# Leaving the always-empty eightieth block out of a routed expert stage

**Profile.** One profiled execution on the slowest core, in us unless ns is written; L12 is line 12 of the kernel. 1 busy time (PEld: TensorE's weight loads), 2 busy tenths in 40 slices (PEclk: granted clock), 3 DMA queues, 4 the chain that ended last, 5 costly groups with the idle time before them and its releaser, 6 DMA issues.

```text
span 522.8 us, 10090 instructions
## 1 busy us (share of the span) xinstructions
PE 514.4 (98%) x3492; PEld 470.5 (90%) x3493; DVE 403.6 (77%) x839; ACT 280.9 (54%) x467; POOL 173.8 (33%) x162
## 2 busy tenths in 40 slices
PE   8999999999999999999999999999999999999997
PEld 7798988878889999999999888989989898989897
DVE  5889457898887686767775378996987869697996
ACT  4777775246655464555554448273735536272652
POOL 0001021111005777777750432524060705133410
PEclk9999999999999999999999999999999999999999
DMA  8927275101113655886585710622062202112111
GB/s 310 398 103 276 87 294 221 61 31 47 46 60 112 195 181 182 245 292 192 177 151 149 251 41 15 219 66 86 21 206 77 82 30 71 52 39 82 42 51 61
DMA packets 29888, 69.29 MB, mean 133 GB/s; under 512 B 5008, under 2 KB 9488, under 8 KB 28816
## 3 DMA queue, kind: packets, MB, share of 16 engines
q1 hardware_dynamic: 22496, 49.68, 26.2%
q0 software_dynamic: 6912, 18.88, 13.6%
q10 hardware_dynamic: 432, 0.09, 0.1%
HBM read 41.37 MB, written 27.26 MB: 131 GB/s over the span
## 4 chain that ended last, share of the span: by engine, by line
PE 86%; DVE 6%; ACT 3%; issue 2%; DMA 1%; POOL 0%; SPq 0%; POOLq 0%; DVEq 0%
PE ps L732 52%; PE ps L939 11%; PE ps L738 8%; PE ps L869 7%; PE ps L971 6%; PE ps L824 1%; DVE probs_f L1570 1%; DMA stage_gu<-in_shared 1%; PE ps L833 1%; DVE acc L1346 1%; ACT probs_f L1240 1%; ACT xn L1075 1%; DMA blk_x<-rows,row 1%; PE ps L886 1%; POOL blk_x L699 0%
## 5 line engine op out<-in xcount | busy, mean ns | idle before, releaser
L719 POOL DMA_INDIRECT rows_y<-ytab,slot x64 | 75.9, 1186 | 135.9 <-DVE acc L1585 120.0
L699 POOL DMA_INDIRECT blk_x<-rows,row x80 | 83.5, 1044 | 58.9 <-DVE row L1450 31.5
L732 PE MATMUL ps<-vv,pT 128*128 128x258 f32 x768 | 97.6, 284 | 0.0
L732 PEld LDWEIGHTS ps<-vv,pT 128*128 128x128 f32 x768 | 95.1, 189 | 1.0
L732 PE MATMUL ps<-xT,shared_w 128*128 128x512 f32 x384 | 93.0, 394 | 1.6 <-DVE sil L1327 1.4
L732 PEld LDWEIGHTS ps<-xT,shared_w 128*128 128x128 f32 x384 | 70.7, 188 | 17.0 <-issue 2.2
L732 PE MATMUL ps<-qT,xbT_hi 128*128 128x512 f32 x256 | 79.5, 392 | 0.5 <-ACT scored_t L1055 0.3
L939 PE MATMUL ps<-expert_w,blk_xT 128*128 x480 | 66.6, 288 | 0.1
L939 PEld LDWEIGHTS ps<-expert_w,blk_xT 128*128 128x128 f32 x480 | 59.7, 190 | 0.5 <-issue 0.5
L732 PEld LDWEIGHTS ps<-qT,xbT_hi 128*128 128x128 f32 x256 | 46.9, 188 | 10.2 <-DVE vv L1250 0.6
L1240 ACT ACTIVATE probs_f<-probs_f 128x1024 f32<-128x1024 f32 x32 | 33.6, 1049 | 35.4 <-DVE probs_f L1570 35.4
(11 more groups left out here) (163 smaller groups left out, 861.1 us busy)
## 6 DMA issues: line engine op xcount, KB each, us to landing
ytab<-blk_y SPq DMA_DIRECT2D x40, 256.0 KB, 2.9
keys<-xT SPq DMA_DIRECT2D x8, 1024.0 KB, 5.6
stage_e<-in_experts SPq DMA_DIRECT2D x16, 384.0 KB, 3.0
rows<-xn SPq DMA_DIRECT2D x8, 512.0 KB, 3.1
xbT_hi<-keys SPq DMA_DIRECT2D x8, 512.0 KB, 6.0
xbT_lo<-keys SPq DMA_DIRECT2D x8, 512.0 KB, 7.7
out<-acc SPq DMA_DIRECT2D x32, 128.0 KB, 1.7
acc<-in_x SPq DMA_DIRECT2D x7, 512.0 KB, 8.9
```

The costliest lines, as they stand in the source:

```text
L699: e.indirect_dma_start(out=blk_x[:, q, n, :], out_offset=None, in_=rows, in_offset=bass.IndirectOffsetOnAxis(ap=row[:, 2 * b + n:2 * b + n ...
L719: e.indirect_dma_start(out=rows_y[:, r, k, :], out_offset=None, in_=ytab, in_offset=bass.IndirectOffsetOnAxis(ap=slot[:, k, i:i + 1], axis=0),
L732: ins = e.matmul(dst, stationary(p, k), moving(q, k), start=(n == 0), stop=(n == total - 1))
```

**Starting point.**

- median of 3 runs: 525.09 us (524.87 to 525.13)
- the profiled execution: 524.75 us, its span 522.8 us
- PE / PEld busy: 514.4 us (98%) / 470.5 us (90%)
- DVE / ACT / POOL busy: 403.6 us (77%) / 280.9 us (54%) / 173.8 us (33%)
- granted TensorE clock: 9 tenths or more in all 40 slices
- chain that ended last: PE 86%, DVE 6%, ACT 3%, issue 2%, DMA 1%
- block stage, gate and up matmuls (L939): 480, 66.6 us; 11% of the chain
- block stage, down matmuls (L971): 240, 38.5 us; 6% of the chain
- DMA: 69.29 MB, mean 133 GB/s

**Task.**

```python
def _L0_ffn_ref(x, Wg, We_gate, We_up, We_down, Ws_gate, Ws_up, Ws_down, Wsg):   # x is the layernorm of (4, 1024, 256)
    xt = x.reshape(-1, D)                                 # 4096 tokens, D = 256
    gates = jax.nn.softmax(xt @ Wg.T, axis=-1)            # 16 experts
    scores, inds = jax.lax.top_k(gates, TOP_K)            # TOP_K = 2
    scores = scores / jnp.sum(scores, axis=-1, keepdims=True)
    g = jnp.einsum('td,ehd->teh', xt, We_gate)            # hidden size 128
    u = jnp.einsum('td,ehd->teh', xt, We_up)
    h = jax.nn.silu(g) * u
    y_all = jnp.einsum('teh,edh->ted', h, We_down)
    y_sel = jnp.take_along_axis(y_all, inds[:, :, None], axis=1)
    y = jnp.sum(y_sel * scores[:, :, None], axis=1)
    shared = jax.nn.silu(xt @ Ws_gate.T) * (xt @ Ws_up.T) @ Ws_down.T     # hidden size 512
    return (y + jax.nn.sigmoid(xt @ Wsg.T) * shared).reshape(B, S, D)

xn = _layernorm(x, axis=-1)
x = x + _L0_attn_ref(xn, ...) + _L0_ffn_ref(xn, ...)      # attention: 4 sequences of 1024, one head of 256
```

**Patch.**

`USED` is the number of blocks that any routing can fill: 8192 choices plus at most 127 rows of padding for each of 16 experts, over 128, rounded down: 79. In the last pair (39) only the first block is gathered, turned, split, multiplied and copied; the counts that semaphores wait for change with it. The store of the pair from `blk_y` to `ytab` is as large as before (its second half holds what a former pair left there, which no slot points to), and all other pairs are untouched.

```diff
--- before.py
+++ after.py
@@ -33,6 +33,8 @@
 
 BLOCKS = TOPK * TILES + NE
 PAIRS = BLOCKS // 2
+
+USED = (TOPK * TILES * P + NE * (P - 1)) // P
 RC = NE + 2
 RLO = 32
 EPS = 1e-5
@@ -47,6 +49,16 @@
 MIDDLE = TILES * P // 2
 HI, LO = 0, 1
 PASSES = ((HI, HI), (HI, LO), (LO, HI))
+
+
+def used(b):
+
+    return min(2, USED - 2 * b)
+
+
+def used_upto(b):
+
+    return min(2 * (b + 1), USED)
 
 
 def shape_constants():
@@ -653,7 +665,7 @@
                         for s in keys_stored:
                             e.wait_ge(s, 16)
                     elif b == 1:
-                        e.wait_ge(blk_downed, 2 * PAIRS)
+                        e.wait_ge(blk_downed, USED)
                     else:
                         e.wait_ge(scores_made, 2 * KT * (b - 1))
                         e.wait_ge(v_projected, BT * (b - 1))
@@ -695,14 +707,14 @@
                         split_waits(e, NE - 1)
                     if b >= XR:
                         e.wait_ge(blk_turned, b - XR + 1)
-                    for n in range(2):
+                    for n in range(used(b)):
                         e.indirect_dma_start(
                             out=blk_x[:, q, n, :], out_offset=None, in_=rows,
                             in_offset=bass.IndirectOffsetOnAxis(ap=row[:, 2 * b + n:2 * b + n + 1], axis=0),
                             bounds_check=TILES * P - 1, oob_is_err=True).then_inc(blk_loaded[q], 16)
                 elif kind == "ones":
 
-                    e.wait_ge(blk_downed, 2 * PAIRS)
+                    e.wait_ge(blk_downed, USED)
                     for n in range(2):
                         for part, fill in ((HI, 1.0), (LO, 0.0)):
                             e.memset(vv[:, n, part, :, D:VC].bitcast(F32), fill).then_inc(ones_made, 1)
@@ -920,9 +932,9 @@
                     ins.then_inc(rows_mapped, 1)
                 elif kind == "blk_turn":
                     b, q = a[0], a[0] % XR
-                    e.wait_ge(blk_loaded[q], 16 * 2 * (b // XR + 1))
+                    e.wait_ge(blk_loaded[q], 16 * (2 * (b // XR) + used(b)))
                     bank = turn_bank(("blk_turn", b))
-                    turn(ps[:, bank, :], [blk_x[:, q, n, k * P:(k + 1) * P] for n in range(2) for k in range(KD)],
+                    turn(ps[:, bank, :], [blk_x[:, q, n, k * P:(k + 1) * P] for n in range(used(b)) for k in range(KD)],
                          blk_turned)
                 elif kind == "blk_gate_up":
                     b, r = a[0], a[0] % 2
@@ -958,7 +970,7 @@
                         e.wait_ge(blk_hT_lo, b - 1)
                     else:
                         e.wait_ge(shared_added, 4 * NCH)
-                    turn(ps[:, 4 + r, :], [blk_h[:, r, n, :] for n in range(2)], blk_h_turned)
+                    turn(ps[:, 4 + r, :], [blk_h[:, r, n, :] for n in range(used(b))], blk_h_turned)
                 elif kind == "blk_down":
                     b, r = a[0], a[0] % 2
                     e.wait_ge(blk_hT_lo, b + 1)
@@ -1166,28 +1178,31 @@
                         e.wait_ge(up, SJ * NCH)
                     else:
                         e.wait_ge(blk_gu, 2 * (b - 1))
-                    copied(blk_xT[:, r, HI, :], ps[:, r, :], blk_xT_hi)
+                    width = used(b) * KD * P
+                    copied(blk_xT[:, r, HI, 0:width], ps[:, r, 0:width], blk_xT_hi)
                 elif kind == "blk_gate_up":
                     b, r = a[0], a[0] % 2
-                    e.wait_ge(blk_gu, 2 * (b + 1))
+                    e.wait_ge(blk_gu, used_upto(b))
                     if b == 0:
                         e.wait_ge(hT_lo, SJ * NCH)
                     if b >= 2:
                         e.wait_ge(blk_hidden, b - 1)
                     gu = ps[:, 2 + r, :].rearrange("p (n c) -> p n c", n=2)
-                    e.activation(blk_sil[:, r, :, :], gu[:, :, 0:HID], ACT.Silu).then_inc(blk_silu, 1)
+                    e.activation(blk_sil[:, r, 0:used(b), :], gu[:, 0:used(b), 0:HID], ACT.Silu).then_inc(blk_silu, 1)
                 elif kind == "blk_hidden":
                     b, r = a[0], a[0] % 2
                     e.wait_ge(blk_h_turned, b + 1)
                     if b >= 2:
                         e.wait_ge(blk_downed, 2 * (b - 1))
-                    copied(blk_hT[:, r, HI, :], ps[:, 4 + r, 0:2 * P], blk_hT_hi)
+                    width = used(b) * P
+                    copied(blk_hT[:, r, HI, 0:width], ps[:, 4 + r, 0:width], blk_hT_hi)
                 elif kind == "blk_down" and a[0] % 2:
                     b, y = a[0], a[0] % XR
-                    e.wait_ge(blk_downed, 2 * (b + 1))
+                    e.wait_ge(blk_downed, used_upto(b))
                     if b >= XR:
                         e.wait_ge(y_stored[y], 16 * (b // XR))
-                    e.activation(blk_y[:, y, :, :], ps[:, 6 + b % 2, :].rearrange("p (n c) -> p n c", n=2),
+                    e.activation(blk_y[:, y, 0:used(b), :],
+                                 ps[:, 6 + b % 2, :].rearrange("p (n c) -> p n c", n=2)[:, 0:used(b), :],
                                  ACT.Copy).then_inc(y_copied_a, 1)
                 elif kind == "qkv_split":
                     n = a[0]
@@ -1466,14 +1481,15 @@
                 elif kind == "blk_turn":
                     b, r = a[0], a[0] % 2
                     e.wait_ge(blk_xT_hi, b + 1)
-                    remainder(blk_xT[:, r, LO, :], ps[:, r, :], blk_xT[:, r, HI, :], blk_xT_lo)
+                    width = used(b) * KD * P
+                    remainder(blk_xT[:, r, LO, 0:width], ps[:, r, 0:width], blk_xT[:, r, HI, 0:width], blk_xT_lo)
                 elif kind == "blk_gate_up":
                     b, r = a[0], a[0] % 2
                     e.wait_ge(blk_silu, b + 1)
                     if b >= 2:
                         e.wait_ge(blk_h_turned, b - 1)
                     gu = ps[:, 2 + r, :].rearrange("p (n c) -> p n c", n=2)
-                    e.tensor_tensor(blk_h[:, r, :, :], blk_sil[:, r, :, :], gu[:, :, HID:2 * HID],
+                    e.tensor_tensor(blk_h[:, r, 0:used(b), :], blk_sil[:, r, 0:used(b), :], gu[:, 0:used(b), HID:2 * HID],
                                     ALU.mult).then_inc(blk_hidden, 1)
                 elif kind == "bias_in":
 
@@ -1485,13 +1501,15 @@
                 elif kind == "blk_hidden":
                     b, r = a[0], a[0] % 2
                     e.wait_ge(blk_hT_hi, b + 1)
-                    remainder(blk_hT[:, r, LO, :], ps[:, 4 + r, 0:2 * P], blk_hT[:, r, HI, :], blk_hT_lo)
+                    width = used(b) * P
+                    remainder(blk_hT[:, r, LO, 0:width], ps[:, 4 + r, 0:width], blk_hT[:, r, HI, 0:width], blk_hT_lo)
                 elif kind == "blk_down" and a[0] % 2 == 0:
                     b, y = a[0], a[0] % XR
-                    e.wait_ge(blk_downed, 2 * (b + 1))
+                    e.wait_ge(blk_downed, used_upto(b))
                     if b >= XR:
                         e.wait_ge(y_stored[y], 16 * (b // XR))
-                    e.tensor_copy(blk_y[:, y, :, :], ps[:, 6 + b % 2, :].rearrange("p (n c) -> p n c", n=2)).then_inc(
+                    e.tensor_copy(blk_y[:, y, 0:used(b), :],
+                                  ps[:, 6 + b % 2, :].rearrange("p (n c) -> p n c", n=2)[:, 0:used(b), :]).then_inc(
                         y_copied_v, 1)
                 elif kind == "qkv_split":
                     n = a[0]
```

**Estimate beforehand.** The prediction took TensorE to bound the kernel where the change acts: 0.22 + 0.72 + 0.11 + 0.49 = 1.54 us saved, net 1.45, so 525.09 less 1.45 gives 523.65 us as stated, range 523.2 to 524.4.

**After the run.** Change in run time: -0.14%.

The kernel with block 79 left out took 524.68 us (median of 22 runs, 523.82 to 526.28), the kernel before 525.44 us on the same chips (22 runs, 524.35 to 526.44). The ratio is 0.9986, with a 95% interval of 0.998 to 0.9992: faster by 0.14%, or 0.76 us, about half of the forecast 1.45 us. The span of the profiled execution went from 522.8 to 522.4 us.

A forecast was written before the change was run, and what follows sets the result against it.

The forecast's parts named there:

- TensorE bounds the end of the block stage, and all of its removed work is on the chain: End of block stage: the chain of waits is TensorE's matmuls and transposes, so all 1.54 us removed counts.
- The term sizes: Block 79's TensorE work: x transposes 0.22 us, gate and up 0.72, hidden-row transpose 0.11, down matmuls 0.49.
- The tail gives about 0.1 us back: Last pair must still pass ScalarE and VectorE, which could return some of 1.54 us; net 1.4 to 1.5 us.
- the work behind gate and up is covered: Behind gate and up, about 0.94 us of TensorE work remains as cover; narrower silu and product need less.
- The wait before the very last down product: End of block stage: the copy of blk_y stays whole, so the 0.30 us wait may grow by 0.1 or so.
- Behind the stage the gain passes on, as TensorE waits for other engines 0.3 us at the longest: From 286 us on: gain should pass on; TensorE's longest wait is 0.3 us, and loads, store and gathers start earlier.
- The way to the other side, waits that now hide coming out in another order behind the stage: Behind the stage: hidden waits come out by 2 us or more, ending at about 525.8 us; slower had chance 0.03.
- within 0.2% of before, a case with a chance of 0.15: Whole kernel: time within 0.2% of before, chance 0.15, beside 0.82 for faster by over 0.2%.

The follow-up runs named there:

- the second profile of the changed kernel: The changed kernel run and profiled once more with no edit: 524.33 us against 525.07 for the kernel before, ratio 0.9983.

**Why the forecast was right about the stage and wrong about the time.**

**The main cause.** The change saves TensorE 1.46 us at the end of the block stage, and in the two profiled executions of the changed kernel 1.0 to 1.15 us of it is lost 205 to 213 us later at one wait. The forecast had the gain pass on whole behind the stage. TensorE's program is 30 instructions shorter (12 matmuls, 12 weight loads, 6 register operations), so the load of its next 16 KB of code comes at a later point of the remaining work: 207.5 to 207.7 us behind the start of the first projection instead of 206.1. There it meets the gather of rows that VectorE adds for the query tile 29, which starts moving its packets at 207.57 us in either kernel. 45 of the gather's 48 packets move at once, and three, one DMA engine's share, only when the code packet is through after 1.2 to 1.3 us; the records name no engine, so that the three stood behind it on one is inferred. VectorE waits 1.5 to 1.6 us for the gather where it waited for nothing, and TensorE 1.3 to 1.4 us for VectorE where it was 0.2. With the addition of these rows moved behind the transposes of the last keys the changed kernel took 523.27 us against 525.07 before the change, the whole gain and a little more, while the same move in the kernel before gave 525.06, nothing. With the 30 instructions put back in TensorE's program as waits, the code load came at 206.15 us, the gather moved whole, and the stretch from the first projection to the transposes of the last keys was 212.05 us instead of 213.1, as before the change (212.02).

The Trainium skill, "Runtime: NRT & Kernel Launch", section "Instruction fetch mechanics", says that a sequencer refills its instruction memory by itself through its own DMA queue, in blocks of 16 KiB, 256 instructions, and calls the cost "mostly hidden". The trace agrees on the size, 30 packets of 16384 bytes for the 7769 recorded instructions of TensorE in the kernel before (7769 / 256 = 30.3), and on TensorE itself, which shows no gap at them; but the cost was not hidden for the gather that met one.

Point by point:

- *TensorE bounds the end of the block stage, and all of its removed work is on the chain*: right. From the last pair's turning of x to the first projection took 7.65 us before (278.97 to 286.62) and 6.12 after (279.04 to 285.16), 1.53 us less; the sum was 1.54. In the second profile of the changed kernel the same stretch took 6.11 us.
- *The term sizes*: 0.22, 0.72, 0.11 and 0.49 were forecast. The chain shows 0.22 for turning x, 0.72 for gate and up, 0.13 for the stretch with the hidden rows' transposes (1.37 to 1.24 us) and 0.46 for the last two down products (0.96 + 0.10 + 0.98 = 2.04 to 1.58). The forecast time itself is 525.09 - 1.45 = 523.64 us and not 523.65.
- *The tail gives about 0.1 us back*, which made 1.45 us of 1.54: right that the work behind gate and up is covered (silu and product were done 0.64 us after gate and up, where 0.94 us of TensorE's work was reckoned to cover them), wrong in the amount. It gave back 0.01 us (1.53 of 1.54); that the lead of 1.46 us fits the forecast is luck, and with the second profile of the changed kernel it is 1.30 us (285.32 against 286.62). The wait before the very last down product did not grow by 0.1, it shrank from 0.30 to 0.18 us, since VectorE's and ScalarE's half-sized steps took 0.27 to 0.29 us. The wait that grew was the one before the down product of pair 38, from 0.22 to 0.41 us, and the saving of the other steps covered it. The other 0.07 us of the lead is that the profiled execution after was that much later already ahead of the stage (279.04 against 278.97).
- *Behind the stage the gain passes on, as TensorE waits for other engines 0.3 us at the longest*: this is the step that failed, and it put the time at 524.68 us, above the range of 523.2 to 524.4. The lead was 1.44 us at 476 us and 0.31 us at 498 us. The list of TensorE's waits showed how little TensorE waited, not how near VectorE was to waiting for a transfer: in the kernel before this gather was issued at 491.72 us, its landing took 3.5 us, and VectorE took up the rows at 495.29, with about 0.1 us between them.
- *The way to the other side, waits that now hide coming out in another order behind the stage*: the right kind of event, one wait of 1.3 us instead of 2 us or more, met by a code load that the forecast had not thought of. It was given a chance of 0.03 of making the kernel slower and too little weight in the middle: the time came out within 0.2% of before, a case with a chance of 0.15.

What stays open: in the profiled executions the loss leaves 0.3 us of gain at the transposes, while the medians of all runs show 0.74 and 0.76. Part of this is the choice of executions: the profiled one of the kernel before took 524.75 us, 0.3 us less than the 525.07 of that kernel's later runs and 0.7 less than the 525.44 of its first, and a profile of the kernel before with nothing but the addition of tile 29's rows moved has its first projection at 286.36 us, 0.26 earlier. Whether the meeting also costs less in some runs is not shown, as no unprofiled run shows its packets. Neither kernel with the 30 instructions put back gave a clean total time, as both came to the first projection about 2 us late (287.45 and 287.44 us against 285.16 and 285.32); that the place of the code load decides is shown by their stretches and not by their times.

**What to carry to other kernels.**

A saving on the bounding engine can be lost at the first transfer that lands just in time for another engine: list the waits of the engines beside it, and for each gather or load take its landing time against the moment it is used. Where the margin is small (here 0.1 us, against a delay of 1.5), issue it earlier or use it later before judging the saving; here that move alone turned 0.74 us into 1.8 us by the medians. And an edit that changes the number of instructions of an engine also moves its code loads against the work, so a difference of some tenths of a per cent far behind the edited place is a reason to look at the instruction packets, not a reason to doubt the edited place.

**What the runs showed that was not expected.**

- At this place one 16 KB code packet moved for 0.97 to 1.34 us in the seven profiles (1.27 us in the first profile of the changed kernel), and the gather of which three packets moved only behind it landed 5.04 us after issue instead of 3.5.
- The code load kept its place relative to the work to 0.15 us in six of seven profiles (206.12, 206.13, 206.15; 207.52, 207.53, 207.65), so such a meeting repeats in the profiles and is no noise. In the seventh, with 31 short blank matmuls at the start, it came at 206.78 us instead of some 206.15, for a reason that is not shown.
- 36 waits on a semaphore that was long there took some 3.3 us at the start of TensorE's program, about 0.1 us each, though the records give each 0.05 us.
- With 31 blank matmuls over 128 columns at the start, these took 0.22 us each for 6.7 us, and the real transposes behind them ran slowly too (8 in 1.93 us against 1.06 us before).
